# Attention of four heads at a time: sums of exponentials in the maximum pass, one logarithm joined to the scores

## The diff under test

- First pass: after the maximum of a tile, the negated maximum (with the self score) goes as a bias, one value per partition and head, into an exponential that ACT takes of the same tile in PSUM, with a running sum (`accum_out`) into `den`; one instruction per head. Its exponentials are not used further, only their sums.
- Between the passes: the self term is added, ACT takes the logarithm, and maximum plus logarithm, in high and low parts, with the weights of the self value, are 17 columns (`rows`) that PE transposes and DVE copies into the query stack. The key stack has rows of ones and zeros that pick the head. So the exponentials of the second pass are already normalised.
- Second pass: the denominators' matmuls, the division and the copies of `pv` and `dn` are gone. A round (`weigh`) multiplies the values of four heads, in 4 rounds a group where there were 8 rounds of two heads with their denominators.
- The self value is weighted by one matmul (`spread_self`) and added by DVE while PSUM is read.
- The stacks are filled by way of DRAM (`keep`, `stack`): 10 larger DMAs a group in place of 24.
- Order: tiles 0 and 1 of the next group's first pass come ahead of this group's second pass. Two units of values and the projections of groups 2 and 3 are moved among the tiles; 19 units lie beside the attention where 16 did.
- Some splits move between DVE, ACT and POOL.

The diff, cut to its core; in the longer bodies the removed lines are left out:

```diff
...
+            def keep(which, part, s, src, ready, count, kept):
+                sp.wait_ge(ready, count)
+                sp.dma_start(qk_rows[s, which, part], src[:, :].bitcast(F32)).then_inc(kept, 16)
+            def stack(dst, n, which, part, s, filled):
+                sp.dma_start(dst[DH * n:DH * n + DH, s].bitcast(F32),
+                             qk_rows[s, which, part].rearrange("(h d) n -> d h n", h=HG)).then_inc(filled, 16)
...
+                keep(0, 0, s, q_hi, qhi_ready, group + 1, hi_kept)
+                keep(0, 1, s, qk_lo, q_split, group + 1, lo_kept)
+                keep(1, 0, s, k_hi, khi_ready, group + 1, hi_kept)
+                keep(1, 1, s, qk_lo, k_split, group + 1, lo_kept)
...
+                for n in range(3):
+                    stack(qst, n, 0, (0, 1, 0)[n], s, qst_in[s])
+                    stack(kst, n, 1, (0, 0, 1)[n], s, kst_in[s])
...
+                    if g == 0 and t < 2:
+                        wait(pe, x3_sum, C * i)
+                    elif g and 2 <= t < 4:
+                        pe.wait_ge(probs_ready, TILES * group - 3 + t)
+                    else:
+                        pe.wait_ge(den_part, TILES * group + t - 1)
+                    for j in range(2):
+                        mm = pe.matmul(sc[t % 2][:, j], qst[0:K_MAX, slot, h0 + j, cols(c)], kst[0:K_MAX, slot, h0 + j, :],
+                                       start=True, stop=True)
+                    mm.then_inc(m_ready, 1)
...
+                def prob_tile(g, t):
+                    slot, group, c, h0 = g % 2, G * i + g, t // 2, 2 * (t % 2)
                     if t < 2:
-                        wait(pe, probs_ready, TILES * group - 1 + t)
+                        pe.wait_ge(rows_in, HG * group + h0 + 2)
+                        pe.wait_ge(den_part, TILES * group + TILES + (t - 1 if g == G - 1 else t + 1))
+                    else:
+                        pe.wait_ge(probs_ready, TILES * group + t - 1)
+                    for j in range(2):
+                        mm = pe.matmul(sc[t % 2][:, j], kst[0:K_ALL, slot, h0 + j, cols(c)], qst[0:K_ALL, slot, h0 + j, :],
+                                       start=True, stop=True)
+                    mm.then_inc(sp_ready, 1)
...
+                def transpose_rows(g):
+                    group = G * i + g
+                    pe.wait_ge(ones_set, 1)
+                    pe.wait_ge(wlo_ready, group + 1)
+                    pe.wait_ge(lselo_ready, group + 1)
+                    pe.wait_ge(nself_ready, group + (2 if g < G - 1 else 1))
+                    for c in range(C):
+                        mm = pe.transpose(ms[0:ROWS, cols(c)], rows[:, c, :], ident)
+                    mm.then_inc(rowsT_ready, 1)
+                def spread_self(g):
+                    group = G * i + g
+                    pe.wait_ge(selw_ready, 1)
+                    pe.wait_ge(rows_in, HG * group + HG)
+                    pe.matmul(ms[:, :], selw_r[0:K_SELF, :], qst[0:K_SELF, g % 2, 0, :], start=True, stop=True
+                              ).then_inc(wb_ready, 1)
...
+                def weigh(g, c):
+                    group = G * i + g
+                    if c == 0:
+                        wait(pe, num_ready, group)
                         if g == 0:
-                            wait(pe, x3_sum, C * i)
+                            pe.wait_ge(v_ready, C * (i + 1))
+                    pe.wait_ge(probs_ready, TILES * group + 2 * c + 2)
+                    for h in range(HG):
+                        row = DH * h
+                        mm = pe.matmul(pv[row:row + DH, :], v_sb[:, c, P * g + row:P * g + row + DH],
+                                       probs[:, 2 * (c % 2) + h // 2, h % 2], start=(c == 0), stop=(c == C - 1),
+                                       tile_position=(0, row))
+                    mm.then_inc(probs_used, 1)
...
+                self_scores(0)
+                for t in range(TILES):
+                    max_tile(0, t)
+                    if t < TILES - 1:
+                        beside_next(3)
+                for g in range(G):
+                    if g < G - 1:
+                        self_scores(g + 1)
+                        max_tile(g + 1, 0)
+                        beside_next((5, 2, 2)[g])
+                        max_tile(g + 1, 1)
                     else:
+                        beside_next(2)
+                    beside_next(2)
+                    transpose_rows(g)
+                    prob_tile(g, 0)
+                    prob_tile(g, 1)
+                    spread_self(g)
+                    if g < 2:
+                        beside_next(2)
+                    elif g == G - 1:
+                        l2_out(i, last, 0, 0)
+                        l2_out(i, last, 0, 1)
                     for c in range(C):
+                        if c < C - 1:
+                            prob_tile(g, 2 * c + 2)
+                            prob_tile(g, 2 * c + 3)
+                        elif g < G - 1:
+                            beside_next(2)
+                        else:
+                            l2_out(i, last, 0, 2)
+                        weigh(g, c)
+                    if g < G - 1:
+                        for t in range(2, TILES):
+                            max_tile(g + 1, t)
+                            beside_next(((1, 1, 1, 1, 2, 2), (1, 1, 1, 1, 2, 2), (1, 1, 2, 2, 2, 2))[g][t - 2])
...
-                act.activation(den[0:half, :], dn[half:P, :], ACT.Copy)
-                act.activation(den[half:P, :], dn[0:half, :], ACT.Copy)
-                act.activation(num[:, :], pv[:, :], ACT.Copy).then_inc(taken, 1)
...
+                for j in range(2):
+                    h = h0 + j
+                    e = act.activation(sc[t % 2][:, j], sc[t % 2][:, j], ACT.Exp, bias=negm[:, s, c, h:h + 1],
+                                       accum_out=den[:, s, c, h:h + 1])
+                e.then_inc(den_part, 1)
...
+                act.activation(eself[:, :, :], arg[:, :, :], ACT.Exp).then_inc(eself_ready, 1)
...
+                act.activation(lnd[:, :, :], den[:, g % 2], ACT.Ln).then_inc(ln_ready, 1)
...
+                    self_weight(i, g)
+                    log_sum(i, g)
                     if g < G - 1:
+                        self_values(i, g)
+                        max_tile(i, g + 1, 0)
+                        max_tile(i, g + 1, 1)
+                    if g < 2:
+                        project_q(i, g + 2)
+                    elif g == 2:
+                        self_values(i, 3)
                     for t in range(TILES):
+                        prob_tile(i, g, t)
+                    if g < 2:
+                        project_k(i, g + 2)
+                    if g == 0 and not last:
+                        x_hi_block(i + 1, 0)
+                        x_hi_block(i + 1, 1)
+                    if g < G - 1:
+                        for t in range(2, TILES):
+                            max_tile(i, g + 1, t)
+                            if g == 2 and not last and t in (4, 6):
+                                x_hi_block(i + 1, t // 2)
+                            if t == 3:
+                                attended(i, g)
+                    else:
+                        attended(i, g)
...
+                dve.tensor_reduce(mx[:, c, h0:h0 + 2], sc[t % 2][:, :, :], AX.X, ALU.max).then_inc(red_ready, 1)
+                dve.wait_ge(red_ready, n)
+                dve.wait_ge(nself_ready, group + 1)
+                if t == 0:
+                    wait(dve, lse_ready, group - 1)
+                dve.scalar_tensor_tensor(out=negm[:, s, c, h0:h0 + 2], in0=mx[:, c, h0:h0 + 2], scalar=-1.0,
+                                         in1=nself[:, s, c, h0:h0 + 2], op0=ALU.mult, op1=ALU.min).then_inc(negm_ready, 1)
...
+                dve.tensor_tensor(den[:, s], den[:, s], eself[:, :, :], ALU.add).then_inc(den_ready, 1)
+                dve.reciprocal(recip[:, :, :], den[:, s]).then_inc(recip_ready, 1)
+                dve.tensor_tensor(wself[:, :, :], eself[:, :, :], recip[:, :, :], ALU.mult).then_inc(wself_ready, 1)
+                wait(dve, rowsT_ready, group)
+                dve.tensor_copy(rows[:, :, 1 + 2 * HG:1 + 3 * HG].bitcast(F32R), wself[:, :, :]).then_inc(whi_ready, 1)
+                dve.tensor_tensor(rows[:, :, 1 + 3 * HG:], wself[:, :, :], rows[:, :, 1 + 2 * HG:1 + 3 * HG], ALU.subtract
+                                  ).then_inc(wlo_ready, 1)
+                dve.tensor_tensor(nlse[:, :, :], negm[:, s], lnd[:, :, :], ALU.subtract).then_inc(lse_ready, 1)
+                dve.tensor_copy(rows[:, :, 1:1 + HG].bitcast(F32R), nlse[:, :, :]).then_inc(lsehi_ready, 1)
+                dve.tensor_tensor(rows[:, :, 1 + HG:1 + 2 * HG], nlse[:, :, :], rows[:, :, 1:1 + HG], ALU.subtract
+                                  ).then_inc(lselo_ready, 1)
+            def spread_rows(i, g):
+                group, s = G * i + g, g % 2
```

(180 more changed lines are left out.)

550 lines of the change are left out of this document (241 added, 309 removed).

## The computation

```python
x = x + Tb @ x                                   # L0, Tb picked by step
x = x + x @ W1.T + b1                            # L1, W1 picked by subject
# L2: attention, 16 heads of 32; query = seq2 + b_self, keys = x and seq2
q = (query @ Wq + bq); k = (key @ Wk + bk); v = (value @ Wv + bv)
score_prev = einsum('bhqd,bhkd->bhqk', q, k[:, :, :l1]) * SCALE      # masked by length
score_self = (q * k[:, :, l1:]).sum(-1, keepdims=True) * SCALE
weights = softmax(concatenate([score_prev, score_self], -1))
attn = einsum('bhqk,bhkd->bhqd', weights[..., :-1], v[:, :, :l1]) + weights[..., -1:] * v[:, :, l1:]
x = x + attn @ Wo + bo
x = x + x @ W3 + b3                              # L3, W3 picked by category
```

## The kernel as it stood

| | value |
|---|---|
| measured, median of 3 | 1504.17 us |
| the profiled execution's own time | 1505.69 us |
| its span | 1503.8 us |
| PE busy | 1427.5 us (95%) |
| PE weight loads busy | 886.2 us (59%) |
| DVE busy | 846.8 us (56%) |
| ACT busy | 573.9 us (38%) |
| POOL busy | 381.1 us (25%) |
| granted TensorE clock, mean | 0.991 |
| chain that ended last | PE 75%, DVE 15%, issue 5%, ACT 3% |

### Its profile

The page is one execution under the profiler, slowest core; times in us unless marked ns, Lnnn a source line. Parts: engine busy times, 40 slices in busy tenths (PEclk is TensorE's granted clock), DMA queues, the critical chain, the costliest instruction groups (busy, mean ns, idle before and its releaser), DMA issues.

```text
span 1503.8 us, 19196 instructions
## 1 busy us (share of the span) xinstructions
PE 1427.5 (95%) x6752; PEld 886.2 (59%) x6752; DVE 846.8 (56%) x893; ACT 573.9 (38%) x786; POOL 381.1 (25%) x288
## 2 busy tenths in 40 slices
PE   6989999999999998999999999999999999999988
PEld 4645657565675546754567555765556555575635
DVE  5436764467545675445763457634775367644653
ACT  3234442345323453245421453224532344423433
POOL 4212323122322234122341223411324123231212
PEclk9999999999999999999999999999999999999989
DMA  5331323223332232322223222241313312231220
GB/s 186 97 89 43 85 77 93 71 56 93 92 85 51 64 97 80 89 57 68 75 85 99 57 74 69 80 104 43 84 57 96 88 43 85 74 96 43 53 60 28
DMA packets 75542, 115.26 MB, mean 77 GB/s; under 512 B 19759, under 2 KB 19887, under 8 KB 75464
## 3 DMA queue, kind: packets, MB, share of 16 engines
q1 hardware_dynamic: 75208, 113.82, 27.3%
q10 hardware_dynamic: 256, 0.26, 0.1%
HBM read 55.02 MB, written 8.41 MB: 42 GB/s over the span
## 4 chain that ended last, share of the span: by engine, by line
PE 75%; DVE 15%; issue 5%; ACT 3%; SPq 1%; POOL 1%; DMA 1%; DVEq 0%; ACTq 0%
PE pv L562 17%; PE sc L460 16%; PE gb L357 13%; PE gb L358 12%; PE gb L359 12%; DVE mx L919 4%; PE dn L509 2%; DVE x_s L811 2%; DVE xres L855 2%; DVE den L879 2%; DVE xres L852 1%; ACT num L625 1%; ACT den L624 1%; PE pv L530 1%; SPq L242 1%
## 5 line engine op out<-in xcount | busy, mean ns | idle before, releaser
L919 DVE TENSOR_REDUCE mx<-sc 128x2 f32<-128x1024 f32 x256 | 301.5, 1223 | 352.9 <-PE sc L460 352.8
L685 ACT ACTIVATE probs<-sc 128x1024 f32<-128x1024 f32 x256 | 258.9, 1024 | 281.2 <-PE sc L460 274.9
L562 PE MATMUL pv<-probs,v_sb 128*32 128x512 f32 x1024 | 271.2, 608 | 0.3 <-ACT probs L685 0.3
L566 PE MATMUL dn<-probs,cst 128*32 128x512 f32 x1024 | 271.3, 608 | 0.0
L460 PE MATMUL sc<-kst,qst 97*128 97x512 f32 x512 | 179.7, 435 | 7.8 <-DMA kst<-k_lo 4.9
L460 PEld LDWEIGHTS sc<-qst,kst 98*128 98x128 f32 x512 | 81.7, 190 | 171.8 <-issue 163.4
L460 PE MATMUL sc<-qst,kst 98*128 98x512 f32 x512 | 178.0, 439 | 2.6 <-DMA qst<-negm 2.6
L729 POOL TENSOR_TENSOR wblk<-raw,wblk 128x512 fp32r<-128x512 f32 x92 | 123.4, 1345 | 195.6 <-ACT wblk L596 195.0
L460 PEld LDWEIGHTS sc<-kst,qst 97*128 97x128 f32 x512 | 92.6, 191 | 83.9 <-issue 60.8
L740 POOL TENSOR_TENSOR q_lo<-q_f,q_hi 128x512 fp32r<-128x512 f32 x32 | 42.6, 1331 | 282.5 <-ACT q_hi L600 282.5
L879 DVE RECIPROCAL den<-den 128x512 f32<-128x512 f32 x32 | 107.1, 3346 | 0.3
(11 more groups left out here) (135 smaller groups left out, 2707.3 us busy)
## 6 DMA issues: line engine op xcount, KB each, us to landing
raw<-in_w_blk SPq DMA_DIRECT2D x64, 256.0 KB, 2.7
qst<-q_hi SPq DMA_DIRECT2D x256, 64.0 KB
kst<-k_hi SPq DMA_DIRECT2D x256, 64.0 KB
raw<-in_Tt SPq DMA_DIRECT2D x32, 256.0 KB, 3.1
raw<-in_seqT SPq DMA_DIRECT2D x32, 256.0 KB, 2.7
qst<-q_lo SPq DMA_DIRECT2D x128, 64.0 KB
kst<-k_lo SPq DMA_DIRECT2D x128, 64.0 KB
out_t<-xres SPq DMA_DIRECT2D x32, 256.0 KB, 3.4
```

The costliest lines, as they stand in the source:

```text
L562: pe.matmul(pv[row:row + DH, :], v_sb[:, c, P * g + row:P * g + row + DH], probs[:, t % 2, j], start=(c == 0), stop=(c == C - 1), tile_pos ...
L566: mm = pe.matmul(dn[row:row + DH, :], ones, probs[:, t % 2, j], start=(c == 0), stop=(c == C - 1), tile_position=(0, row))
L685: act.activation(probs[:, t % 2], sc[t % 2][:, :, :], ACT.Exp, scale=SCALE).then_inc(probs_ready, 1)
L919: dve.tensor_reduce(mx[:, c, h0:h0 + 2], sc[t % 2][:, :, :], AX.X, ALU.max).then_inc(red_ready, 1)
```

## On the chip

The edit cost 10.5% of the run time.

The changed kernel takes 1662.5 us (median of 4 runs, 1656.8 to 1666.6) against 1503.8 us before: ratio 1.1049, 95% interval 1.101 to 1.1088. It is slower, by 159 us.

A forecast was written before the change was run, and what follows sets the result against it. The prediction took TensorE as the bound before and the two score buffers after: 127 us an element against 120, with tail and fill 7 to 11 saved, 60 to 90 in eight, so 1425 us, range 1360 to 1485.

The forecast's parts named there:

- the first group's maxima: Start of an element's attention: the first group's own maxima beside 21 chunks take 19 us.
- three periods of a group: Middle of an element's attention: three group periods, at about 28.3 us a group, take 85 us.
- the last second pass: End of an element's attention: the last group's second pass takes 15.5 us.
- That TensorE bounds the attention before: Attention before the change: TensorE is the bound, at 29.8 us a group and 1.66 us a second-pass tile.
- the second pass loses half of its rounds: Second pass: half the rounds go, saving TensorE about 4.0 us a group, 128 us in all, the gain's ceiling.
- The bound moves to the score buffers: First pass: two score buffers become the bound, 3.5 to 3.7 us for two tiles, 10.8 for six.
- Second pass and the chain between the passes: Eight second-pass tiles, bound by ScalarE, 8.4 us; row chain, last round, self value and a split, together 9 us.
- 33 us as the way to be slower: Slower case, chance 0.08: exponential with sum 0.9 us or more, small operations between passes doubled; about 1525 us.
- The fill by way of DRAM may cost 2: Filling the stacks through DRAM: may cost 2 us an element, against a tail that hides three chunks more.

The follow-up runs named there:

- run 32: Not a run label: 'in that run 32 us' gives a wait of 32 us, in the run with all three costs out, 1514.4 us.

## Review

### Why the prediction was wrong

The forecast was 1425 us (1360 to 1485), a gain of 79; measured were 1662.5 us, a loss of 159.

**The main cause.** The change takes 128 us of matmuls from TensorE and puts in their place waits for other engines and for transfers; after those waits the clock of TensorE halves. Two serial chains of nearly equal length now hang on a group: the score buffers (scores, maximum, negation, exponentials), and the fill of the next group's stacks by way of DRAM. With the first pass's exponentials left out alone the kernel still took 1641.5 us, with the fill's transfers issued earlier alone 1644.6, with idle matmuls that keep the clock up alone 1607.8. With the first two together it took 1585.5 us, and with all three 1514.4 us, within 1% of the kernel before. Of the 159 us, 148 lie in these three; none of them is the cause alone.

**Where the forecast's sum failed.** It put the attention of an element, from the first maximum tile to the last round, at 119.5 us (19 for the first group's maxima, 85 for three periods of a group, 15.5 for the last second pass). It took 149.0 (676.2 to 825.2): 25.2 for the first group's maxima and 123.8 for the rest, where the sum has 100.5. These 29.5 us, eight times, are 236 us, and the forecast is off by 237. The terms follow one by one.

**That TensorE bounds the attention before, and that the second pass loses half of its rounds.** Right: the rounds with values take 142.9 us of TensorE, where rounds of values and denominators, side by side, covered 271. Before:

```profile
L562 PE MATMUL pv<-probs,v_sb 128*32 128x512 f32 x1024 | 271.2, 608 | 0.3 <-ACT probs L685 0.3
L566 PE MATMUL dn<-probs,cst 128*32 128x512 f32 x1024 | 271.3, 608 | 0.0
```

**The bound moves to the score buffers.** Right in kind, too small in size. The forecast put two tiles at 3.5 to 3.7 us, 10.8 us for six. In the trace one buffer comes round in 4.49, 4.73 and 4.62 us (724.01, 728.50, 733.23, 737.85), and the six take 13.8. The timeline of the second of these rounds, with what VectorE did at the start of the first (start, duration):

```profile
724.14 0.75 DVE L1077 SCALAR_TENSOR_TENSOR vself<-pv,bcol,vself 128x512 f32<-128x512 f32 x1 [9.73 <-PE pv L600]
...
724.81 0.74 DVE L1000 SCALAR_TENSOR_TENSOR qk_lo<-gb,bcol,k_hi 128x512 fp32r<-128x512 f32 x1
...
725.47 1.21 DVE L1017 TENSOR_REDUCE mx<-sc 128x2 f32<-128x1024 f32 x1
...
728.50 0.74 PE L545 MATMUL sc<-kst,qst 97*128 97x512 f32 x2 [1.89 <-ACT sc L714]
...
729.48 1.22 DVE L1017 TENSOR_REDUCE mx<-sc 128x2 f32<-128x1024 f32 x1 [1.16 <-PE sc L545]
...
730.40 1.28 POOL L877 TENSOR_TENSOR at_s<-vself,at_s 128x512 fp32r<-128x512 f32 x1 [3.46 <-ACT at_s L745]
730.74 0.96 DVE L1022 SCALAR_TENSOR_TENSOR negm<-mx,nself 128x2 f32<-128x2 f32 x1
...
731.73 0.66 ACT L714 ACTIVATE sc<-sc,negm 128x512 f32<-128x512 f32 x1 [1.41 <-DVE negm L1022]
732.32 0.19 ACT L714 ACTIVATION_READ_ACCUMULATOR sc<-sc,negm 128x1 f32 x1
732.41 0.65 ACT L714 ACTIVATE sc<-sc,negm 128x512 f32<-128x512 f32 x1
...
732.98 0.20 ACT L714 ACTIVATION_READ_ACCUMULATOR sc<-sc,negm 128x1 f32 x1
```

In this round the scores need 0.98 us until VectorE starts (0.6 was assumed), the two exponentials 1.45 with their reads of the sum (1.25), and the negation 0.96 (0.2), while a GpSimd instruction runs beside it. That slow negation is not the rule: the mean of all 256 is 0.26. In the round before it the negation took 0.24, and VectorE came late instead, 1.46 us after the scores had started, since it first added the self value and split k for the next group.

**Second pass and the chain between the passes: 8.4 and 9 us, 28.3 a group in all.** Too small by 2.7: from the next group's tile 0 (737.85) to the second pass's first scores (744.36) are 6.5 us, and from there to the next group's tile 2 (757.93) 13.6, together 20.1 against 17.4. Some 1.2 us of that is half clock, six matmuls of 0.43 us in place of 0.23 from 746.11 on. The forecast had the second pass go at the pace of ScalarE, 2.04 us for two exponentials. A round of four heads takes 2.3 us (716.00 to 718.29), since the scores, the exponentials and the values wait for each other over two buffers: 1.0 for the values and 1.3 for four scores, which is 0.93 where nothing holds them, while ScalarE too stands idle 0.26 us in that round.

In all a group takes 33.85 us. The forecast named 33 us as the way to be slower, at the wrong odds and for another reason: that an exponential with its sum would cost 0.9 us or more, and the small operations between the passes twice what it assumed. The exponential costs 0.73 here (1.45 for two). And 33 us a group went with 1525 us there; the rest of the way to 1662.5 is in the terms that follow.

**"The fill by way of DRAM may cost 2" us an element.** This term failed. In the element shown TensorE's matmuls wait for it 5.1 us before the first tile of group 0 and 2.7 before that of group 1, 7.8 in all; over the kernel 13 times, 49.0 us, always in these two groups. The clock falls after these waits, and in the later groups the fill is the hidden second chain. Six transfers of 256 KB are issued together, and 7 us pass from the issue of the last until it has landed. Before, 24 smaller ones went out as each part was ready, and TensorE waited for them once in the whole run:

```profile
PE sc L460 <- DMA kst<-k_lo: 4.9, 1, 4.9
```

The first group's maxima took 25.2 us (676.2 to 701.38), not 19: the wait for the next fill is 2.7 of the 6.2, and about 2.0 more lie between its first two tiles, where the clock was still low (4.56 us from 676.17 to 680.73, against 2.53 from 680.73 to 683.26).

**The clock was not in the sum.** Every duration was taken from a trace at 0.991, for a kernel in which TensorE would wait. Pairs of kernels that differ by idle matmuls alone put this term, which the forecast had at nothing, at 55 us without other edits (1662.5 and 1607.8 us), at 71 us with the other two costs out (1585.5 and 1514.4 us), and at 37 to 61 us in three pairs between. These are net of the idle matmuls' own time. It doesn't explain the loss by itself: with the clock at 0.994 the kernel is still 103 us slower than before, and above the range of the forecast.

**What stays open.** The run with all three costs out is still no faster than the kernel before, so the gain of the removed rounds is not found in it. A group there takes 29.5 us from tile 2 to tile 2 (664.31 to 693.78), as much as the 29.8 of before, though it has no exponentials in its first pass: the six maximum tiles take 11.1 us, with VectorE's maxima of 1.22 us following each other at 1.43 and 1.57, and the rest takes 18.4, of which idle matmuls are 1.4. So the forecast's 28.3 us was not reached even without what it feared. TensorE still waits in that run 32 us for GpSimd's splits of weights, 20 for the negated maximum and 29 for the rows between the passes; this was not taken apart. Filling the stacks straight from the chip's buffers, as before, with the rest of the change was not tried.

### What to carry to other kernels

Work taken from the busiest engine is a gain only while that engine stays fed: before counting on the saving, write down the buffer loop with every hand-over, and the second-longest chain beside it. If two are of nearly one length, removing either shows little (here 21 and 18 us), and removing both shows the cost (77 us). Durations taken at full clock hold only if TensorE doesn't wait; independent matmuls put into the wait are a cheap test of whether the clock is part of a loss, but they can hide the wait itself, so use few. Six transfers issued together at the end of a chain landed 7.0 us after the last was issued; issued as the parts were ready, the last landed after 4.6 (685.68 in the run with the early transfers alone).

### What the runs showed of the hardware

- The clock halved in a stretch with only short waits. From 725 to 745 us of the changed kernel TensorE was busy for 14.2 of 20 us, its longest wait was 1.94 us, and the granted clock was 1.00; then it fell to 0.50 (746 to 748 us) and was back at 1.00 in 749 to 750. With 5 to 24 idle matmuls in the waits the mean over the kernel was 0.994. The Trainium skill, TensorE: Matmul & The Clock Gate, section "What's actually happening", says that the throttled state is the default and activity releases it; the traces agree (0.50 in 880 to 885 us, after the wait for the stacks; 1.00 from 600 to 1000 us with matmuls in the waits).
- 336 matmuls of about 0.24 us (eight in 1.94 us), work that nobody needs, made a kernel 71 us faster (1585.5 to 1514.4 us).
- An exponential of 128x512 with a running sum takes 0.66 us and a separate read of the sum 0.20 us; the read overlaps the next exponential, so that they follow at 0.68 us (727.00, 727.68, 728.36).
- A VectorE operation on 128x2 elements, 0.16 us by itself, took 0.96 us while a GpSimd subtraction of 128x512 ran (730.40 to 731.68), and ended with it; the mean over 256 is 258 ns. The Trainium skill, SBUF — State Buffer, section "SBUF: two separate sides", calls the port pair that the two share an exclusive lock held for a whole instruction, among others where VectorE has two inputs in SBUF and GpSimd reads SBUF, as here; this row agrees.
